# A macaron layer on eight cores: the FFN weight stays in SBUF while it is quantised, and the stores of FFN 1 move to another engine

### What does this kernel compute?

```python
def ffn(x, weight):                       # 2048 x 2048, run twice with the same weight
    w_scale = jnp.maximum(jnp.mean(jnp.abs(weight)), 1e-06)
    w_quant = jnp.clip(round(weight / w_scale), -1.0, 1.0)
    a_scale = jnp.clip(jnp.max(jnp.abs(x), axis=-1, keepdims=True), 1e-08, None)
    x_quant = jnp.clip(round(x * (127.0 / a_scale)), -127.0, 127.0)
    return jnp.einsum('bsi,oi->bso', x_quant, w_quant) * (w_scale * (a_scale / 127.0))

x = x + 0.5 * ffn(layernorm(x), weight)              # FFN 1; x is 4 x 4096 x 2048
x = x + attention(layernorm(x), wq, wk, wv, wo)      # causal, 16 heads of 128
x = x + 0.5 * ffn(layernorm(x), weight)              # FFN 2
```

### What was edited?

All 16 weight chunks get a staging place of their own, laid over `wq` with an offset of 8 KB, so chunk c is quantised into a place whose earlier contents are already used, and no chunk is loaded twice. Three x tiles instead of two are loaded, normalised and rounded between the chunks of the first pass, and a third place for a transposed tile is added. Tiles 0 and 1 both follow the quantisation, chunk by chunk, in eight PSUM banks. GpSimd issues the stores of y1 and `ylnT`, with the wait for the transpose; SyncE issues loads and transposes. The weight for the first head group is loaded behind GpSimd's first three tiles of stores. `wq` is saved for FFN 2 in eight stores of 1 MB at tiles 17 to 24 (before: four of 2 MB at 20 to 23), and the first stream is loaded at tile 26 (before: at tile 31).

```diff
-        stage = [at(f"stage{i}", 104 + 8 * i, [128, D]) for i in range(NSLOT)]
-        xbuf = [at(f"xbuf{i}", kb, [128, D]) for i, kb in enumerate((64, 72, 104, 112, 120))]
+        stage = [at(f"stage{i}", 8 + 8 * i, [128, D]) for i in range(NIC)]
+        xbuf = [at(f"xbuf{i}", 64 + 8 * i, [128, D]) for i in range(5)]
+        xfirst = [at(f"xfirst{i}", 164 + 8 * i, [128, D]) for i in range(3)]
...
+        xqTb = [at(f"xqTb{i}", kb, [128, NIC, 128], BF16) for i, kb in enumerate((152, 156, 192))]
...
             for n in range(NIC):
-                c, sl = load_order(n), sum_slot(n)
-                if n >= NSLOT:
-                    y.wait_ge(a_wabs if n % 2 == 0 else v_wabs, (n - NSLOT) // 2 + 1)
-                y.dma_start(stage[sl][:, :], wfT[c * 128:(c + 1) * 128, :]).then_inc(l_st[sl], 16)
-                if n in (3, 5):
-                    load_x(n // 2 - 1)
-            trans_x(0)
-            trans_x(1)
-            for c in range(NSLOT, NIC):
-                sl = quant_slot(c)
-                y.wait_ge(v_wq, sl + 1)
-                y.dma_start(stage[sl][:, :], wfT[c * 128:(c + 1) * 128, :]).then_inc(l_st[sl], 16)
-            for t in range(2, 5):
-                load_x(t)
-            for t in range(NT):
-                if t >= 1 and t + 4 < NT:
-                    load_x(t + 4)
-                if t >= 1 and t + 1 < NT:
+                y.dma_start(stage[n][:, :], wfT[n * 128:(n + 1) * 128, :]).then_inc(l_st[n], 16)
+                if n in (1, 4, 7):
+                    load_x(n // 3)
+            for t in range(3):
+                trans_x(t)
+            load_x(3)
+            load_x(4)
+            for t in range(2, NT):
+                if t + 3 < NT:
+                    load_x(t + 3)
+                if t + 1 < NT:
                     trans_x(t + 1)
-                if t == NT - 1:
-                    store_y1(t - 1)
-                    load_stream(0)
-                    load_stream(1)
-                elif t >= 1:
-                    store_y1(t - 1)
-                if t >= 20 and t < 24:
-                    c = slice((t - 20) * 4, (t - 20) * 4 + 4)
+                if t == 2:
+                    trans_y(0)
+                trans_y(t - 1)
+                if t >= 17 and t < 25:
+                    c = slice((t - 17) * 2, (t - 17) * 2 + 2)
...
+                if t == 26:
+                    load_stream(0)
+            load_stream(1)
+            trans_y(NT - 1)
...
-            g.wait_ge(v_wq, NIC)
+            def store_y1(t):
+                if t < OWN:
+                    g.wait_ge(v_y1, 4 * t + 4)
+                    g.dma_start(s_y1own[t, :, :], y1b[t % 2][:, :]).then_inc(l_y1st[t % 2], 16)
+                g.wait_ge(l_tr[t % 2], 16 * (t // 2 + 1))
+                g.dma_start(s_ylT[t, :, :], ylnT[t % 2].ap().rearrange("p c n -> p (c n)")).then_inc(l_ylT[t % 2], 16)
+            for t in range(3):
+                store_y1(t)
             for hg in range(NHG):
                 st = hg % 2
                 if hg == 1:
+                    for t in range(3, NT):
+                        store_y1(t)
...
             for ic in range(NIC):
                 e.wait_ge(v_wq, ic + 1)
-                for oc in range(4):
-                    mm = e.matmul(bank(oc), xqTb[0][:, ic, :], wq[:, ic, oc * 512:(oc + 1) * 512],
+                for n in range(8):
+                    mm = e.matmul(bank(n), xqT_of(n // 4)[:, ic, :], wq[:, ic, n % 4 * 512:(n % 4 + 1) * 512],
                                   start=(ic == 0), stop=(ic == NIC - 1))
...
             for n in range(1, NIC, 2):
...
-                if n == 7:
-                    stats_of(0)
-                if n == 9:
-                    absmax_of(0)
-                    round_of(0)
-                    stats_of(1)
+                if n in (3, 7, 11):
+                    stats_of(n // 4)
+                if n in (5, 9, 13):
+                    t = n // 4 - 1
+                    absmax_of(t)
+                    round_of(t)
+                    seq(v.tensor_mul(st_stb[t][:, :], st_a[:, :], st_inv[:, :]))
...
-            v.wait_ge(v_r, 1)
-            scale_of(0)
-            absmax_of(1)
-            round_of(1)
-            scale_of(1)
+            for t in range(3):
+                seq(v.tensor_mul(st_stb[t][:, :], st_stb[t][:, :], wscB[:, :]))
```

More of the change, by code:

```diff
@@ L27, in own_tiles @@
     return [t for t in range(NT) if (0 if (t % 4) in (0, 3) else 1) == j]
-NSLOT = 12
 MAGIC = 12582912.0
[L34 to L44, removed]
 UNITS = [u for t5 in range(8) for u in
@@ L122, in build @@
         l_const = sem("l_const")
-        l_st = [sem(f"l_st{i}") for i in range(NSLOT)]
+        l_st = [sem(f"l_st{i}") for i in range(NIC)]
         l_x = [sem(f"l_x{i}") for i in range(5)]
-        l_tr = sem("l_tr")
+        l_tr = [sem("l_tr0"), sem("l_tr1")]
         l_trx = [sem("l_trx0"), sem("l_trx1")]
@@ L218, in build, with x_of, xqT_of @@
         wq = at("wq", 0, [128, NIC, D], BF16)
-        stage = [at(f"stage{i}", 104 + 8 * i, [128, D]) for i in range(NSLOT)]
-        xbuf = [at(f"xbuf{i}", kb, [128, D]) for i, kb in enumerate((64, 72, 104, 112, 120))]
[L222 to L227, removed]
-        sqA = at("sqA", 160, [128, D], BF16)
-        absA = at("absA", 200, [128, D], BF16)
+        stage = [at(f"stage{i}", 8 + 8 * i, [128, D]) for i in range(NIC)]
+        xbuf = [at(f"xbuf{i}", 64 + 8 * i, [128, D]) for i in range(5)]
+        xfirst = [at(f"xfirst{i}", 164 + 8 * i, [128, D]) for i in range(3)]
+        y1b = [at(f"y1b{i}", 104 + 8 * i, [128, D]) for i in range(2)]
+        y1ln = [at(f"y1ln{i}", 120 + 4 * i, [128, D], BF16) for i in range(2)]
+        ylnT = [at(f"ylnT{i}", 128 + 4 * i, [128, NIC, 128], BF16) for i in range(2)]
+        xmA = at("xmA", 136, [128, D])
+        xqb = [at(f"xqb{i}", 144 + 4 * i, [128, D], BF16) for i in range(2)]
+        xqTb = [at(f"xqTb{i}", kb, [128, NIC, 128], BF16) for i, kb in enumerate((152, 156, 192))]
+        sqA = at("sqA", 160, [128, D], BF16)
+        absA = at("absA", 188, [128, D], BF16)
+        def x_of(t):
+            return xfirst[t] if t < 3 else xbuf[t % 5]
+        def xqT_of(t):
+            return xqTb[2] if t == 2 else xqTb[t % 2]
         Kt = [at(f"Kt{i}", 97 * i, [128, 2, T], BF16) for i in range(2)]
@@ L264, in load_x, with trans_x, trans_y @@
             def load_x(t):
-                b = t % 5
-                if t >= 5:
+                if t == 3:
+                    y.wait_ge(v_wq, 12)
+                if t >= 8:
                     y.wait_ge(v_y1, 4 * (t - 5) + 4)
[L268 to L272, removed]
+                y.dma_start(x_of(t)[:, :], x0[t * 128:(t + 1) * 128, :]).then_inc(l_x[t % 5], 16)
+            def trans_x(t):
+                y.wait_ge(a_xq, t + 1)
+                if t >= 3:
+                    y.wait_ge(p_ffn, 4 * max(t - 2, 1) + 4)
+                y.dma_start_transpose(out=xqT_of(t)[:, :, :], in_=xqb[t % 2][:, :]).then_inc(l_trx[t % 2], 16)
+            def trans_y(t):
                 b = t % 2
-                if t < OWN:
-                    y.wait_ge(v_y1, 4 * t + 4)
-                    y.dma_start(s_y1own[t, :, :], y1b[b][:, :]).then_inc(l_y1st[b], 16)
                 y.wait_ge(a_yln, t + 1)
@@ L279, in store_y1 @@
                     y.wait_ge(l_ylT[b], 16 * (t // 2))
[L280 to L288, removed]
+                y.dma_start_transpose(out=ylnT[b][:, :, :], in_=y1ln[b][:, :]).then_inc(l_tr[b], 16)
             def load_stream(m):
@@ L299, in load_stream @@
                     y.wait_ge(v_y1, 4 * NT)
-                    y.wait_ge(l_wqst, 64)
+                    y.wait_ge(l_wqst, 128)
                 if m >= 3:
@@ L306, in _ @@
             for n in range(NIC):
-                c, sl = load_order(n), sum_slot(n)
-                if n >= NSLOT:
-                    y.wait_ge(a_wabs if n % 2 == 0 else v_wabs, (n - NSLOT) // 2 + 1)
-                y.dma_start(stage[sl][:, :], wfT[c * 128:(c + 1) * 128, :]).then_inc(l_st[sl], 16)
-                if n in (3, 5):
-                    load_x(n // 2 - 1)
-            trans_x(0)
-            trans_x(1)
-            for c in range(NSLOT, NIC):
-                sl = quant_slot(c)
-                y.wait_ge(v_wq, sl + 1)
-                y.dma_start(stage[sl][:, :], wfT[c * 128:(c + 1) * 128, :]).then_inc(l_st[sl], 16)
-            for t in range(2, 5):
-                load_x(t)
-            for t in range(NT):
-                if t >= 1 and t + 4 < NT:
-                    load_x(t + 4)
-                if t >= 1 and t + 1 < NT:
-                    trans_x(t + 1)
-                if t == NT - 1:
-                    store_y1(t - 1)
-                    load_stream(0)
-                    load_stream(1)
-                elif t >= 1:
-                    store_y1(t - 1)
-                if t >= 20 and t < 24:
-                    c = slice((t - 20) * 4, (t - 20) * 4 + 4)
-                    if t == 20:
```

(103 more changed lines are left out.)

### What did one profiled run look like?

The page is one execution under the profiler, slowest core; times in us unless marked ns, Lnnn a source line. Parts: engine busy times, 40 slices in busy tenths (PEclk is TensorE's granted clock), DMA queues, the critical chain, the costliest instruction groups (busy, mean ns, idle before and its releaser), DMA issues.

```text
span 2753.4 us, 52220 instructions; the slowest of 8 cores (2742.3 to 2753.4 us)
## 1 busy us (share of the span) xinstructions
PE 2571.1 (93%) x17090; PEld 1489.8 (54%) x17090; DVE 1132.9 (41%) x2492; ACT 1293.2 (47%) x1841; POOL 31.2 (1%) x33
## 2 busy tenths in 40 slices
PE   0599999989999999999999999999999989999999
PEld 0144444446666666666666666666666644444444
DVE  4767767633332332233233233233233223544443
ACT  3655655531155555555555555555555585111110
POOL 0000000000000000000000000000000000000000
PEclk9899999999999999999999999999999999999999
DMA  9899989784442352352352352352322194433332
GB/s 283 176 244 242 248 215 270 187 166 141 160 108 97 101 112 96 97 116 91 101 117 87 105 117 83 104 122 80 114 70 76 32 218 136 123 115 115 113 94 77
DMA packets 325766, 368.33 MB, mean 134 GB/s; under 512 B 204160, under 2 KB 269712, under 8 KB 312720
## 3 DMA queue, kind: packets, MB, share of 16 engines
q1 hardware_dynamic: 273568, 331.38, 40.3%
q0 software_dynamic: 51952, 33.63, 9.1%
HBM read 281.16 MB, written 67.11 MB: 126 GB/s over the span
## 4 chain that ended last, share of the span: by engine, by line
PE 81%; DMA 6%; SPq 4%; DVE 3%; issue 3%; ACT 2%; DVEq 0%; ACTq 0%
PE ps L498 24%; PE ps L495 16%; PE ps L538 9%; PE ps L576 8%; PE ps L590 8%; PE ps L523 8%; PE ps L458 7%; DMA ylnT<-y1ln 2%; SPq L288 2%; DMA xqTb<-xqb 2%; ACT Pt L723 2%; PE ps L512 1%; DMA stage<-wfT 1%; SPq L311 1%; DVE wq L860 1%
## 5 line engine op out<-in xcount | busy, mean ns | idle before, releaser
L723 ACT ACTIVATE Pt<-ps,negc 128x512 bf16<-128x512 f32 (+3 forms) x1280 | 783.5, 624 | 656.1 <-PE ps L523 645.7
L495 PE MATMUL ps<-wv_sl,ylstr 128*128 128x256 bf16 x4096 | 604.9, 273 | 0.0
L498 PE MATMUL ps<-ylstr,wk_sl 128*128 128x512 bf16 x2048 | 568.0, 380 | 10.2 <-DMA ylstr<-s_ylT 10.2
L538 PE MATMUL ps<-Vh,Pt 128*128 128x129 bf16 x4352 | 458.6, 221 | 34.4 <-ACT Pt L723 12.9
L458 PE MATMUL ps<-wq,xqTb 128*128 128x512 bf16 x1984 | 435.9, 382 | 41.3 <-DMA xqTb<-xqb 37.7
L538 PEld LDWEIGHTS ps<-Vh,Pt 128*128 128x128 bf16 x4352 | 336.6, 98 | 224.1 <-issue 80.4
L523 PE MATMUL ps<-Qt,Kt 128*128 128x512 bf16 (+3 forms) x1280 | 446.1, 349 | 0.3
L495 PEld LDWEIGHTS ps<-wv_sl,ylstr 128*128 128x128 bf16 x4096 | 380.7, 98 | 92.1
L458 PEld LDWEIGHTS ps<-wq,xqTb 128*128 128x128 bf16 x1984 | 194.0, 98 | 283.4 <-issue 56.4
L498 PE MATMUL ps<-ylstr,wq_sl 128*128 128x512 bf16 x1024 | 286.9, 379 | 0.0
L498 PEld LDWEIGHTS ps<-ylstr,wk_sl 128*128 128x128 bf16 x2048 | 185.7, 98 | 161.5 <-issue 13.4
(11 more groups left out here) (91 smaller groups left out, 1657.2 us busy)
## 6 DMA issues: line engine op xcount, KB each, us to landing
ylstr<-s_ylT SPq DMA_DIRECT2D x64, 2048.0 KB, 8.4
xbuf<-x SPq DMA_DIRECT2D x32, 1024.0 KB, 6.6
stage<-wfT SPq DMA_DIRECT2D x20, 1024.0 KB, 27.3
s_y1own<-y1b SPq DMA_DIRECT2D x16, 1024.0 KB, 5.7
s_ylT<-ylnT SPq DMA_DIRECT2D x32, 512.0 KB, 3.3
ybuf<-s_y1own SPq DMA_DIRECT2D x16, 1024.0 KB, 4.9
y_out<-ybuf SPq DMA_DIRECT2D x16, 1024.0 KB, 4.6
wk_sl<-wkT POOLq DMA_DIRECT2D x8, 1024.0 KB, 18.1
```

Source lines behind the costliest of these rows:

```text
L495: mm = e.matmul(pbank[n % 2][:, 0:256], ylstr[m % 3][:, j, ic, :], wsl[st]["v"][:, ic, :], start=(ic == 0), stop=(ic == NIC - 1))
L498: mm = e.matmul(pbank[n % 2], wsl[st][kind][:, ic, j * 128:(j + 1) * 128], ylstr[m % 3][:, :, ic, :], start=(ic == 0), stop=(ic == NIC - 1))
L538: mm = e.matmul(obank[:, li // 2, li % 2, :], Pt[g % 4][:, li * 128:(li + 1) * 128], Vh[hg % 2][:, kt, dc, :], start=(s in FIRST and li % ...
L723: a.activation(out=Pt[g % 4][:, off:512], in_=Sps[g % 3][:, off:512], func=AF.Exp, bias=negc[hg % 2][:, dc:dc + 1]).then_inc(a_exp, 1)
```

### What were the times without the change?

| | us |
|---|---|
| lowest of three runs (highest 3168.75) | 2754.76 |
| profiled execution, its own time | 2755.25 |
| profiled execution, span of the slowest core | 2753.4 |
| spans of the eight cores | 2742.3 to 2753.4 |
| TensorE matmul busy (share of the span) | 2571.1 (93%) |
| VectorE busy | 1132.9 (41%) |
| ScalarE busy | 1293.2 (47%) |
| first matmul of tile 1 | 110.4 |
| first projection matmul | 597.8 |

### Did it help?

Run time stayed within half a per cent, up by 0.25%.

The changed kernel takes 1.0025 times as long as the kernel before (95% interval 1.0017 to 1.0034): medians of 2766.1 us against 2759.5 us. In some executions one die runs at a lower granted clock throughout; these are left out of every ratio and median here, and of a profile that holds such a die the cores of the other are read. The profiled execution took 2766.14 us (span 2764.6 us, core 3; before 2755.25 us, also core 3). A gain of some 54 us was forecast, and the kernel became 7 us slower.

The account below looks back on a forecast made before the run. Bound first by loading and quantising the FFN weight, then by TensorE. FFN 1 ending 43 us earlier and 11 us at the first projection take the profiled 2755 to about 2701; predicted 2702 us, within 2684 to 2724.

Parts of the forecast that it names:

- Quantising earlier, and tiles 0 and 1 with it: Start of FFN 1: quantising starts near 72 us and ends near 104 instead of 108; two tiles follow it instead of one.
- Where the first wait falls: Early FFN 1: TensorE runs on to about 121 us; tile 3 is the first that waits and begins near 128.
- SyncE no longer waits, so most later waits go: FFN 1 after tile 3: SyncE no longer waits for each transpose to land, most later waits go, 9 us left.
- 29 tiles at 14.06 us: FFN 1 from tile 3: 29 tiles of 14.06 us are 408 us; FFN 1 ends near 545, before at 587.6.
- The end: First projection: 10.2 us wait for the first stream falls to about 1, first 48 matmuls lose their slow clock; 11 us.
- The rival of the prediction: FFN 1: DMA queues set the pace, 29 tiles at 16.8 us, end near 615, kernel near 2772; slower had chance 0.03.

### Why was the prediction wrong?

**The main cause.** The stores that moved to GpSimd run beside the x transposes and make them longer than a tile on the slowest core. In the 13 tiles 4 to 16 an x transpose took 16.7 us instead of 8.0 to land, TensorE needs 14.06 us for a tile, and the 13 tiles took 234.4 us instead of 194.9. That is 39.5 us lost, against 14.7 us won at the start and 10.2 + 4.8 us later. With the first head group's weights loaded late in every case, GpSimd's stores gave 2765.3 us (1.0008 of the kernel before), the same stores issued by SyncE behind the x transpose about 2729 us (0.9878). With GpSimd still issuing them, one wait that holds the y1 store until the x transpose has landed gave 2736.9 us (0.9916): by the ratios, 25 of those 36 us hang on the time at which the y1 store starts. FFN 1 ended at 607.6 us; the forecast had about 545.

**Quantising earlier, and tiles 0 and 1 with it: right.** Quantising began at 73.0 us (75.4 before; near 72 was forecast), and two tiles followed it.

**Where the first wait falls: half right.** The forecast let tile 3 wait until 128 us and the rest run on. In fact tile 3 didn't wait, tile 4 did: TensorE stood 17.9 us and began it at 157.5 us, where the forecast puts it at 142. At the end of tile 3, TensorE was 31 us ahead of the kernel before (139.6 against 170.9 us); of this, 14.7 us were left when tile 4 began. Tile 4 was rounded and its x transpose issued at 136.5 us, and this transpose took 20.8 us to land, where tile 3's, alone, had taken 4.3. The y transposes of tiles 0 and 1 went out just ahead of it, and GpSimd's next two stores 0.8 and 1.3 us behind it; the sum of the forecast had no price for either.

**"SyncE no longer waits, so most later waits go": this step failed.** The forecast held that with SyncE's wait for each transpose moved to GpSimd, most later waits of TensorE would go, and left 9 us for them. The wait was counted as pure loss. But in SyncE's one queue the stores also stood behind the x transpose, or had gone out ahead of the x load. On GpSimd the y1 store of a tile stands behind the previous ylnT store, which waits for the y transpose; around its landing, a 1 MB load, an x transpose, and stores of 0.5 and 1 MB start within 4 us. The wait for transposed x rose from 37.7 to 61.5 us instead of falling. The step itself wasn't senseless: with the stores on SyncE, weights late, dropping the wait for the y transpose took 2740.6 us to about 2729. But even there 33.8 us of waiting for transposed x were left (core 4), so 9 us was too little by itself.

**29 tiles at 14.06 us: mis-sized.** A long wait is paid twice. In tiles 4 to 16 the granted clock was 0.91 of 2.4 GHz instead of 1.00, after idle stretches of up to 18 us, and the busy time of as many matmuls rose by 14.5 us (195.9 against 181.5 us).

**The end: right.** The 10.2 us before the first projection fell to 0, and its first 48 matmuls took 10.7 us instead of 12.8.

**The rival of the prediction** had the right suspect, DMA queues that set the pace, at 16.8 us for a tile; 18.0 us was measured, but for 13 tiles and not for 29, since tiles from 16 on have no y1 store. Its cause, full DMA queues as such, isn't what the runs show: the same kinds of transfers moved at 254 GB/s with SyncE's stores and no wait for the y transpose, at 253 with ScalarE's, and at 218 with GpSimd's.

**The longest new piece of the chain was worth nothing.** A y1 store took 34.2 us to land behind the first head group's weights and held VectorE for 19.2 us. With the weights loaded 24 tiles later, stall and weights were gone from there, and the time stayed (2765.3 us): the x transposes, 17.5 us each, set the pace anyway. With SyncE's stores the late weights cost a wait of 13 us near the end of FFN 1.

**What stays open.** With the same stores on ScalarE's queue the kernel took 2731.3 us, although both stores, the x load and the x transpose started within about 3 us of each other there too. So neither a second queue nor the four transfers at once explain the loss. Two things differ: the queue, and the order, since ScalarE's stores went out 2.0 and 0.3 us ahead of the x transpose and GpSimd's some 2 us behind it. No run separates them. On core 4 of the changed kernel GpSimd's y1 store was issued 0.1 us behind the x transpose, which then took 10.3 us, about as with ScalarE's stores (10.7), against 16.7 on core 3, where the store came 2.5 us behind. That speaks for the order, but SyncE's x load also stood 3.3 us ahead of the transpose there and 0.7 us on core 3, so it isn't a test. Why 2 us matter isn't shown. The last 6 to 10 us (by the ratios) between GpSimd's held stores and the other two weren't taken apart: they may come from its queue or from the ylnT stores, which stayed early. Of the 27 us by which the best variant misses the forecast, the trace shows waits of 7.5 us before tile 4 and 13.6 us beside the late weights. With SyncE's stores and the wait for the y transpose, the weights cost such a wait at either place: tile 4 waited 21.9 us with the weights early and 11.2 with them late, and late weights added a wait of 13 us near the end.

The Trainium skill, "DMA: Bandwidth & Descriptors", section "Queues, rings and completion order", says that each DMA engine takes the queues that have work in turns, packet by packet. The trace agrees as far as it goes: a transpose behind which the stores queue landed in 5.9 us, one with stores on another queue in 10 to 17 us. No run shows the order of the packets themselves, nor whether this taking of turns is what lengthens a transpose. The same page of the Trainium skill, section "SWDGE vs HWDGE vs iDMA", gives plain copies and transposes to SyncE and ScalarE and leaves GpSimd casts, accumulation and irregular transfers. The times here agree: 2729 and 2731 us against 2765 for plain copies from GpSimd. But with GpSimd's y1 store held it was 2737 us: most of the difference went with the moment of issue, not with the engine.

### What carries over to other kernels?

A transfer that moves to another engine's queue isn't free: ask at which event it will now start, and what starts beside it. An engine that issues several stores in order couples them: here a y1 store that was ready waited for the y transpose of another tile. Hold the store that nobody needs soon until the transfer that somebody waits for has landed, or put it behind that transfer in the same queue. Before removing the longest piece of the chain, look whether a steady wait of every tile would fill the gap. And look at more cores than the slowest: here the profiled execution gained 8.7 us on core 4 and lost 11.2 on core 3, and comparing the two showed what the slowest alone did not.

### What did the hardware show beyond that?

Busier DMA engines can move less: in tiles 4 to 16 their busy share rose from 0.95 to 1.12 with GpSimd's stores while the rate fell from 246 to 218 GB/s. A second queue alone doesn't do it, since with ScalarE's stores the rate was 253 GB/s. And with the stores on SyncE, transposes got faster without the wait for the y transpose than with it: 5.9 us for x and 4.4 us for y on core 4, against 8.4 and 6.7 us on core 3 of the kernel that waits. Part of this may be the x load ahead of the x transpose, which was issued 3.3 us before it instead of 0.5.
